# First attention block: q and k split once per batch and spread by one-pass matmuls; the remainder of the layer input formed by GpSimd alone

## What was changed

In the first block qkT is gone. The rope sum stays in rot[:, 0], and a new step "parts", once per batch for q and once for k, makes qk_hi (ACT, a rounding copy) and qk_lo (DVE, a subtraction). A pack is then two matmuls of F32R operands into one bank, selg[n, 0] times qk_hi and selg[n, 1] times qk_lo, and ACT alone drains it, straight into q_even or q_odd or (with the bias onesc) into k_all. lam and the 32 DVE instructions of line 869 are gone. selg has four times the elements (128 x 2048); it is loaded into the room of pT and rounded by POOL ahead of all of POOL's steps. yT gives way to oT.

In the layers both halves of xs_lo are on POOL, one behind the other; the 24 DVE instructions of line 922 are gone.

The input loads change too: x comes in four loads, one per batch, the first of them ahead of all; ten loads (the up and rope weights, the rope tables, bv, selg, onesc, wo_a) are issued by ACT, where before SP issued them all. The table of places is another one: the modulation no longer runs first, and many steps have a new number.

```diff
 PLACES_A = {
-    "pack": dict(tensor=-6.2, vector=-6.0, scalar=-6.0, gpsimd=-5.4),
+    "parts": dict(vector=-7.9, scalar=-7.9),
+    "pack": dict(tensor=-6.45, scalar=-6.45, gpsimd=-5.7),
...
 PLACES = {
-    "shift_parts": dict(vector=-0.05, gpsimd=-0.35),
+    "shift_parts": dict(gpsimd=-0.4),
-    "swap": dict(sync=0.45),
+    "swap": dict(sync=0.75),
...
 # PE, pack
-                pe.wait_ge(s_qk, nth_a["qk", b, n])
+                pe.wait_ge(s_selg, 1)
+                pe.wait_ge(s_qk_lo, nth_a["parts", b, n])
                 pe.wait_ge(*bank_a.free(*step))
-                engine.matmul(bk, selg[:, g, :], qkT[:, b % 2, n, :], start=True, stop=True).then_inc(fills, 1)
+                engine.matmul(bk, selg[:, n, 0, g, :], qk_hi[:, n, :], start=True, stop=False)
+                engine.matmul(bk, selg[:, n, 1, g, :], qk_lo[:, n, :], start=False, stop=True).then_inc(fills, 1)
...
 # DVE
-                engine.tensor_tensor(qkT[:, b % 2, n, :], rot[:, 0, :], rot[:, 2, :], ALU.add).then_inc(s_qk, 1)
+                engine.tensor_tensor(rot[:, 0, :], rot[:, 0, :], rot[:, 1, :], ALU.add).then_inc(s_qk, 1)
+            elif kind == "parts":
+                b, n = k
+                dve.wait_ge(s_qk_hi, nth_a[step])
+                engine.tensor_tensor(qk_lo[:, n, :], rot[:, 0, :], qk_hi[:, n, :].bitcast(F32), ALU.subtract).then_inc(s_qk_lo, 1)
...
-            elif kind == "pack":
...
-                engine.scalar_tensor_tensor(out=k_all[:, g % 2, :] if n else q3[b % 2][:, g, :], in0=hi[:, :].bitcast(F32),
-                                            scalar=lam[:, n:n + 1], in1=bk, op0=ALU.mult, op1=ALU.add).then_inc(empties, 1)
...
-            elif kind == "shift_parts":
-                f, = k
-                rows, late = halves[1]
-                hi_, lo_ = (w_[rows, f % NXS, WIN + late:] for w_ in (xs_hi, xs_lo))
-                dve.wait_ge(s_xhi, 2 * f + 2)
-                engine.tensor_tensor(lo_, rT[rows, f % B, 0:T - late], hi_.bitcast(F32), ALU.subtract).then_inc(s_xlo[1], 1)
...
 # ACT
+            elif kind == "parts":
+                b, n = k
+                act.wait_ge(s_qk, nth_a[step])
+                if b:
+                    act.wait_ge(*bank_a.full("pack", b - 1, n, NG - 1))
+                engine.copy(qk_hi[:, n, :], rot[:, 0, :]).then_inc(s_qk_hi, 1)
             elif kind == "pack":
...
-                engine.activation(hi[:, :], bk, ACT.Identity, bias=onesc[:, 0:1] if n else 0.0).then_inc(s_hi, 1)
+                if n:
+                    engine.activation(k_all[:, g % 2, :], bk, ACT.Identity, bias=onesc[:, 0:1]).then_inc(empties, 1)
+                else:
+                    engine.copy(q3[b % 2][:, g, :], bk).then_inc(empties, 1)
...
 # POOL, ahead of its first step
+        pool.wait_ge(s_a, 16 * 10)
+        engine.tensor_copy(selg[:, :, :, :, :].rearrange("p n w g m -> p (n w g m)"), selg_raw).then_inc(s_selg, 1)
...
-                rows, late = halves[0]
-                hi_, lo_ = (w_[rows, f % NXS, WIN + late:] for w_ in (xs_hi, xs_lo))
-                pool.wait_ge(s_xhi, 2 * f + 1)
-                engine.tensor_tensor(lo_, rT[rows, f % B, 0:T - late], hi_.bitcast(F32), ALU.subtract).then_inc(s_xlo[0], 1)
+                for j, (rows, late) in enumerate(halves):
+                    hi_, lo_ = (w_[rows, f % NXS, WIN + late:] for w_ in (xs_hi, xs_lo))
+                    pool.wait_ge(s_xhi, 2 * f + j + 1)
+                    engine.tensor_tensor(lo_, rT[rows, f % B, 0:T - late], hi_.bitcast(F32), ALU.subtract).then_inc(s_xlo, 1)
+                    pool.wait_ge(s_xlo, 2 * f + j + 1)
```

More of the change, by code:

```diff
@@ L155, in order_a @@
             put(8 * b + 0.8 * n, "qk", b, n)
+            put(8 * b + 0.8 * n, "parts", b, n)
         for g in range(NG):
@@ L168, in order_a @@
                     put(place + half + c / 2, "weighted", b, g, half, c)
-    start = [(-20.0, ("mod",))] * (engine in ("tensor", "vector", "scalar"))
-    return start + [(place, step) for place, _, step in sorted(timed)]
+    return [(place, step) for place, _, step in sorted(timed)]
 def tile(n):
@@ L361, in build @@
     ctkv = sb(sa, "ctkv", [AQ, T])
[L362 to L364 removed]
+    rot = sb(sa, "rot", [P, 2, T])
+    qk_hi = sb(sa, "qk_hi", [P, 2, T], F32R)
+    qk_lo = sb(sa, "qk_lo", [P, 2, T], F32R)
     k_all = sb(sa, "k_all", [P, 2, T], F32R)
@@ L431, in build @@
     for step in plan_a["scalar"]:
-        if step[0] in ("xT", "hT", "ct", "oT", "norm2", "rT"):
+        if step[0] in ("xT", "hT", "ct", "pack", "oT", "norm2", "rT"):
             bank_a.drain("act", *step)
     for step in plan_a["vector"]:
-        if step[0] in ("mod", "rope", "v", "pack", "maxima", "peaks", "divide", "proj"):
+        if step[0] in ("mod", "rope", "v", "maxima", "peaks", "divide", "proj"):
             bank_a.drain("dve", *step)
@@ L438, in build @@
     s_const = sem("s_const_loaded")
-    s_x = sem("s_x_loaded")
+    s_x = [sem(f"s_x{b}_loaded") for b in range(B)]
+    s_c, s_down = sem("s_c_loaded"), sem("s_wd_loaded")
     s_a = sem("s_weights_a_loaded")
@@ L571, in tensor @@
                 pe.wait_ge(s_mod, 3)
-                pe.wait_ge(s_x, 48)
+                pe.wait_ge(s_c, 32)
+                pe.wait_ge(*bank_a.free(*step))
                 for j in range(6):
@@ L1487, in constants @@
     c["ropes"] = np.ascontiguousarray(np.repeat(np.sin(r), 2, axis=1).T * sgn[:, None])
-    selg, onesc = np.zeros((P, NG, P), f), np.zeros((P, 1), f)
-    lam = np.zeros((P, 2), f)
-    for g in range(NG):
-        for h in range(AG):
-            for k in range(3):
-                for d in range(AD):
-                    selg[(AG * g + h) * AD + d, g, 32 * h + AD * k + d] = 1
-    for h in range(AG):
-        onesc[32 * h + 3 * AD, 0] = lam[32 * h + 3 * AD, 1] = 1
-        lam[32 * h + 2 * AD:32 * h + 3 * AD, 0] = -1
-        lam[32 * h + AD:32 * h + 2 * AD, 1] = -1
-    c.update(selg=selg, onesc=onesc, lam=lam)
+    selg, onesc = np.zeros((P, 2, 2, NG, P), f), np.zeros((P, 1), f)
+    blocks = (((0, 1), (2,)), ((0, 2), (1,)))
+    for g, h, d, n, part in itertools.product(range(NG), range(AG), range(AD), range(2), range(2)):
+        for k in blocks[n][part]:
+            selg[(AG * g + h) * AD + d, n, part, g, 32 * h + AD * k + d] = 1
+    onesc[3 * AD::32, 0] = 1
+    c.update(selg=selg, onesc=onesc)
     half = np.arange(0, DH, 2, dtype=f)
```

162 lines of the change are left out of this document (80 added, 82 removed).

## The program it belongs to

```python
# x: (4, 512, 128); 16 heads in both blocks
h = layernorm(x) * (1 + ca) + sa                     # sa, ca, ga, sb, cb, gb = silu(c) @ wmod
# first block: 16 heads of 8 features, full attention over 512 tokens
ct_q, ct_kv = h @ Wd_q + b, h @ Wd_kv + b            # 128 -> 64
query = ct_q @ Wu_q + b + rope(ct_q @ Wq_r + b)      # 128 features
key   = ct_kv @ Wu_k + b + rope(h @ Wk_r + b)
value = ct_kv @ Wu_v + b
attn  = softmax(query @ key.T / sqrt(144))           # per head, 512 x 512
x = x + ga * ((attn @ value) @ Wo + b)
h = layernorm(x) * (1 + cb) + sb
# second block: 6 layers on h
for i in range(6):
    t = shift_tokens(h)                              # upper 64 features one token later
    q, k, v = split(t @ Wqkv[i])                     # 16 heads of 64
    q, k = rotary(l2norm(q)), rotary(l2norm(k))      # windows of 32 tokens, each sees itself and the one before
    h = local_attention(q, k, v) @ Wo[i] + h
    t = shift_tokens(h)
    h = (a * gelu(gate)) @ W2[i] + h                 # a, gate = split(layernorm(t) @ W1[i])
x = x + gb * h
```

## Baseline

| | |
|---|---|
| time, median of 3 runs | 1975.84 us (1966.84 to 1978.34) |
| the profiled execution | 1975.51 us, its span 1973.7 us |
| mean granted TensorE clock | 0.990 |
| PE busy | 1808.0 us, 92% |
| DVE busy | 1682.5 us, 85% |
| POOL busy | 1272.3 us, 64% |
| ACT busy | 1190.9 us, 60% |
| first block, then six layers | about 0 to 360 us, then to 1973.7 us |

### Profiler output for the unedited kernel

The page is one execution under the profiler, slowest core; times in us unless marked ns, Lnnn a source line. Parts: engine busy times, 40 slices in busy tenths (PEclk is TensorE's granted clock), DMA queues, the critical chain, the costliest instruction groups (busy, mean ns, idle before and its releaser), DMA issues.

```text
span 1973.7 us, 49730 instructions
## 1 busy us (share of the span) xinstructions
PE 1808.0 (92%) x19284; PEld 1227.4 (62%) x19284; DVE 1682.5 (85%) x2794; ACT 1190.9 (60%) x2134; POOL 1272.3 (64%) x1650
## 2 busy tenths in 40 slices
PE   6999999789989999999999999999999999999986
PEld 2444444366666666666666676666666666676764
DVE  3777786799889989898999899998999899989982
ACT  1455566456666566656665666666656665666654
POOL 5112012577678777777876887767877778777761
PEclk9999999899999999999999999999999999999998
DMA  2000001345455555555555555545564546455552
GB/s 57 1 1 6 6 1 55 104 167 178 151 171 177 173 164 165 175 165 165 172 177 165 169 171 178 181 144 182 163 195 156 169 157 194 161 182 163 179 163 66
DMA packets 189287, 274.87 MB, mean 139 GB/s; under 512 B 23358, under 2 KB 85372, under 8 KB 188924
## 3 DMA queue, kind: packets, MB, share of 16 engines
q1 hardware_dynamic: 189052, 271.69, 42.4%
HBM read 71.33 MB, written 52.43 MB: 63 GB/s over the span
## 4 chain that ended last, share of the span: by engine, by line
DVE 37%; PE 34%; issue 10%; POOL 10%; ACT 8%; DMA 0%; SPq 0%; POOLq 0%; DVEq 0%; ACTq 0%
DVE turned L931 11%; DVE kz L951 11%; PE psum L558 4%; DVE rd L967 3%; PE psum L774 3%; PE psum L614 3%; PE psum L735 3%; POOL u L1313 3%; PE psum L637 3%; PE psum L560 2%; PE psum L559 2%; PE psum L746 2%; PE psum L714 2%; DVE smax L958 2%; PE psum L628 2%
## 5 line engine op out<-in xcount | busy, mean ns | idle before, releaser
L931 DVE SCALAR_TENSOR_TENSOR turned<-psum,vecs,tabs 128x1024 f32<-128x1024 f32 x384 | 487.9, 1271 | 18.4 <-POOL u L1313 6.8
L1108 ACT ACTIVATE sq<-psum 128x512 f32<-128x512 f32 x384 | 226.2, 589 | 112.3 <-PE psum L560 112.2
L1302 POOL TENSOR_TENSOR sdiff<-sdiff,rqs 128x512 f32<-128x512 f32 x192 | 201.1, 1047 | 126.9 <-DVE sdiff L963 121.2
L1313 POOL TENSOR_TENSOR qT<-turned,swapped 128x512 f32<-128x512 f32 x192 | 242.8, 1287 | 52.9 <-PE psum L714 50.7
L951 DVE TENSOR_TENSOR kz<-u,psum 64x512 f32<-64x512 f32 x384 | 259.4, 675 | 4.0 <-PE psum L702 0.7
L1313 POOL TENSOR_TENSOR u<-turned,swapped 128x512 f32<-128x512 f32 x192 | 242.1, 1282 | 14.6 <-DMA swapped<-turned 14.4
L1286 POOL TENSOR_TENSOR px<-px,rd 128x512 f32<-128x512 f32 x192 | 201.4, 1049 | 73.1 <-DVE rd L969 73.0
L558 PE MATMUL psum<-xs_hi,wqk_hi 128*128 128x512 f32 x384 | 183.6, 478 | 61.0 <-DVE turned L931 60.3
L735 PEld LDWEIGHTS psum<-pxT,v 128*64 128x64 f32 x6144 | 194.7, 138 | 69.5 <-issue 63.3
L735 PE MATMUL psum<-pxT,v 128*64 128x64 f32 x6144 | 221.2, 225 | 1.9 <-DMA pxT<-scratch 1.0
L746 PEld LDWEIGHTS psum<-onT,wo 128*128 128x128 f32 x1536 | 197.1, 191 | 21.4 <-issue 7.0
(11 more groups left out here) (182 smaller groups left out, 3710.2 us busy)
## 6 DMA issues: line engine op xcount, KB each, us to landing
swapped<-turned SPq DMA_DIRECT2D x384, 256.0 KB, 2.5
scratch<-pt SPq DMA_DIRECT2D x192, 256.0 KB, 2.2
pxT<-scratch SPq DMA_DIRECT2D x384, 128.0 KB, 2.9
v<-v SPq DMA_DIRECT2D x192, 192.0 KB, 2.5
w_raw<-in_wqkv SPq DMA_DIRECT2D x36, 256.0 KB, 3.1
v<-v SPq DMA_DIRECT2D x144, 64.0 KB, 2.2
wo<-in_wo SPq DMA_DIRECT2D x12, 256.0 KB, 3.3
w_raw<-in_w SPq DMA_DIRECT2D x12, 170.5 KB, 2.7
```

Source lines behind the costliest of these rows:

```text
L931: engine.scalar_tensor_tensor(out=turned[:, n % NROT, :, :], in0=both, scalar=vec(("ks" if which else "qs", i)), in1=tabs[:, 2 * which:2 * ...
L1108: engine.activation(sq[:, n % NSQ, :], bank(n % 2), ACT.Square).then_inc(s_sq, 1)
L1302: engine.tensor_tensor(sdiff[:, :, :], sdiff[:, :, :], r_, ALU.mult).then_inc(s_weigh, 1)
L1313: engine.tensor_tensor(u[:, n % GT, :] if which else qT[:, m_, :], turned[:, n % NROT, 0, :], swapped[:, n % NSWAP, :], ALU.add).then_inc( ...
```

## Expected

PE bounds the first block; PE and DVE are both nearly full in the layers. Terms -13.5 - 3 + 0 - 1.4 + 0.8 + 0 = -17.1 from 1975.5 gave 1958 us, its own range 1950 to 1966, overall range 1935 to 1974.

## Measured

Run time went down by 0.84%.

The changed kernel takes 1954.24 us (median of 6 runs, 1949.21 to 1960.44), the kernel before on the same chips 1969.15 (1966.84 to 1978.34). The ratio is 0.9916 [0.9887, 0.9945]. The forecast was 1958.

What follows compares the result with a forecast made beforehand.

Steps and rivals of the forecast that it cites:

- Packs and drain, -16.5: First block: shorter packs on PE save 0.9 a group, 13.5 us; draining by ACT alone saves 3 (ends 0 and 5.7).
- The parts, 0: First block: eight ACT copies and eight DVE subtractions, some 5.5 us on each engine, lie in slack and cost nothing.
- Start and first group, 0 and -1.4: Start: 1/sigma at 14.5 to 16.5, no change (ends -1 and +4); first group: shorter chain to the packs, -1.4.
- its mark for "wrong", 18: Start: POOL's first 1/sigma coming after 18 us would show the forecast wrong.
- The seam, +0.8: Between first block and layers: head tiles some 2 us later, projection's drain as much earlier; +0.8 (ends -1 and +3).
- xs_lo in the layers, 0: Layers: DVE loses 35 us of work but waits 1.5 longer at rT; 0 (ends -1.5 and +0.4 a pass).
- the layers gain too: Rival, layers: turned and the next stretch that DVE ends start earlier, 0.9 a pass, 21 us more; 1937, chance 0.21.
- The swap, 0 with an end of +9: Layers: swap issued 0.3 to 0.4 later, behind the copies of v; taken as 0, up to 9 us over 23 passes.
- the swap decides: Rival, layers: the later swap costs 0.4 a pass, 9 us, half of the first block's gain; 1967, chance 0.17.
- The slower rival: Rival, layers: swap behind ACT's drain of v delays POOL's u, 1.6 us a pass, 37 us; 1996, chance 0.05.
- the pack of 0.5 and k_all: First block, signs of being right: a pack takes 0.5 us on PE, and k_all is gone from PE's waits.
- passes shorter by half a microsecond or more: Layers, sign of being wrong: the forecast expected passes as long as before.

Runs made afterwards that it cites:

- first_only: The changed kernel with the old table of the layers and the second half of xs_lo on DVE again: 1961.4 us, ratio 0.9958 to the kernel before.
- pack_4pass: The changed kernel with each pack as one float32 matmul of qk_hi, qk_lo left out of the pack: 1962.94 us, ratio 0.9977 to the kernel before.
- before_again: The kernel before, unchanged, run for a second profile: 1968.43 us, ratio 0.999.
- layers_only: The kernel before with both halves of xs_lo on POOL and the new table of the layers: 1967.98 us, ratio 0.9987.
- xslo_split: The changed kernel with the second half of xs_lo back on DVE, new table kept: 1972.43 us, ratio 1.0023 to the kernel before.
- start2: The changed kernel with POOL's clearing memsets waiting for the modulation and selg rounded between the two: 1942.79 us, ratio 0.987 to the kernel before.
- the run seam: The changed kernel with the second block's head steps of the first pass at their old place in the order: 1950.86 us, ratio 0.9906.
- pool_old_order: first_only with both halves of xs_lo on POOL at the old number, -0.35, old table kept: 1960.02 us, ratio 0.9945 to the kernel before.
- selg_late: The changed kernel with POOL's rounding of selg moved behind its two memsets of the k tiles: 1954.91 us, ratio 0.9923 to the kernel before.
- start_swap: start2 with the swap's old number, so the swap is issued ahead of the copies of v: 1936.39 us, ratio 0.9841 to the kernel before.

## Review

### Why the prediction came out as it did, step by step

- **Packs and drain, -16.5: right in kind, near in size partly by luck.** A pack saves what was forecast, 0.9 for a group. At an equal clock (before and first_only) the stretch to the last weighted sum fell by 19.0 us, 16.8 in PE's busy time and 2.2 in its idle time: 2.5 more than forecast. Over all profiles it fell by 14, since the new kernels stand at TensorE's lower level for 10 to 25 us there and the old ones for 3 to 10, a term that the forecast does not have. pack_4pass puts 10 to 11 of the 14 on the pack's matmuls (13.5 forecast); the 3 of the drain are not shown, since the waits for k_all and q_even fell by 5.2 and those for xn and peaks rose by 5.7, near the end that the step had at 0.
- **The parts, 0: held.** qk_lo took 691 ns at least, 694 in the median, so "I add nothing" was wrong for three of the eight: those that ran while POOL copied k_all took 744, 1130 and 1122 ns (at 64.06, 131.41 and 208.33), the other five 691 to 694. That is the contention that the forecast weighed and put at nothing for the sum, which held: PE waited for qk_lo only in the first group.

```profile
L862 DVE TENSOR_TENSOR qk_lo<-rot,qk_hi x8: 691/694/1130, 33.1 to 217.1; 128x512 fp32r<-128x512 f32 x8
```

- **Start and first group, 0 and -1.4: came out at +0.7 to +4.4 by pairs of profiles.** The cast of selg took 1.89, not 2.5, but began at 15.96, since the loads ended late; 1/sigma came at 17.95, beyond the forecast's 14.5 to 16.5 and short of its mark for "wrong", 18. At 38.10 PE waited 2.70 for qk_lo. Against that, the q weights' matmuls ran faster in after, at 28.00, than in before, at 25.90:

```profile
28.00 2.81 PE L603 MATMUL psum<-ctq,wq 64*128 64x512 f32 x6 [0.86 <-ACT ctkv L1065]
```

```profile
25.90 5.45 PE L597 MATMUL psum<-ctq,wq 64*128 64x512 f32 x6 [0.86 <-ACT ctkv L1061]
```

  The same start gave first maxima at 46.8, 43.5 and 39.6 in before, before_again and layers_only, so +0.5 against before_again says nothing by itself. The first record of the clock stands at 43.4, 34.3 and 25.7 in these three. Pairs with like records say more: after (26.7) came 4.4 later than layers_only, xslo_split (34.8) 0.7 later than before_again. That 9 us lay open in the start, and that POOL's order sets them, start2 shows; the forecast did not look for it.
- **The seam, +0.8: came out at +4.2**, beyond its end of +3. The mechanism that the step named (the later head tiles) is not the cause, by the run seam. PE's busy time there grew by 4.9 with 10.2 us more at the lower clock; why the clock stood lower is open.
- **xs_lo in the layers, 0: the step that failed.** The layers measured -14.0 between the two profiles, -11.7 by the means, the late swap's cost included: -0.6 a pass, inside the step's ends (-1.5 and +0.4), but the term taken was 0. I cost it at nothing because DVE would wait 1.5 longer at rT. That took 0.96 of the 1.48; the rest ended the wait of PE for turned that stands right ahead of down in two passes of three. The step read one pass, of the minority. The rival "the layers gain too" named the right mechanism (turned starts earlier, the next stretch ends earlier) and a price of 0.9 a pass, where 0.6 came; I held against it that DVE already waits at rT, which is true and takes only two thirds. That POOL's second half must stand ahead of px, pool_old_order shows: otherwise three quarters of the gain go again (1303.8 against 1294.4, from 1307.0).
- **The swap, 0 with an end of +9: a cost of some 6 us**, from POOL's waits for swapped, 25 us more in sum, and PE's for rn behind them, some 3 to 6 more. The mechanism of "the swap decides" was at work, inside the end given. The slower rival was not: no 1.6 us a pass.
- **The sum.** Forecast -17.1, measured -14.9 by the medians and -19.8 between the profiles of before_again and after, of which the second is the fastest of its six. The forecast time of 1958 also set out from 1975.5, where the kernel before takes 1969.15 here: so the time came 4 us lower than forecast with a gain 2 us smaller. Of its own signs, the pack of 0.5 and k_all came, and so did one that it had listed as wrong, passes shorter by half a microsecond or more. The total is near because errors of opposite sign met: the layers 14 too little gain, the seam 3.4, the start with its first group 1.9, the first block 4.9 and the rest 1.1 too much, by the table: -14.0 + 11.3 = -2.7, the distance from -17.1 to -19.8.

### What to carry to other kernels

Where passes of a loop are laid out by a table, no single pass stands for them: list the wait in question over all passes, and read one of each kind, before costing a removed instruction at nothing. An instruction taken from a nearly full engine shifts only part of its time into that engine's next wait; the rest goes to whoever waits for what stands behind it. And move work onto an engine together with its place in that engine's order: the same instruction, one place later, gave back three quarters of its gain. Before a stretch of two profiles is compared, look how long TensorE's clock stood at its lower level in each: here 10 us more of it hid 4 us of the first block's gain.

### What the runs showed of the hardware

- **A small instruction of DVE held for a whole memset of POOL.** In selg_late, DVE's TENSOR_SCALAR of 128x4 lasted 6.36 us and ended with POOL's memset; the same took 0.17 in start_swap, where POOL stood idle. A later one of 128x8 lasted 3.44, again to the memset's end. The Trainium skill (SBUF — State Buffer, "Who interferes with whom") says that a VectorE instruction in a two-port mode and a GpSimd instruction lock each other out for the whole instruction, and counts tensor_scalar among those that can enter such a mode. The held instructions fit that rule, down to one of four elements a lane; in which mode they ran no trace here shows.
- **xs_lo on POOL alone is faster for each half.** 1176 ns in the median, against 1722 on POOL and 1477 on DVE when the halves ran side by side.

```profile
L1313 POOL TENSOR_TENSOR xs_lo<-rT,xs_hi x48: 1087/1176/1288, 335.1 to 1795.0; 64x512 fp32r<-64x512 f32 x24, 64x511 fp32r<-64x511 f32 x24
```

- **A subtraction of two SBUF tiles on DVE is slower beside POOL's copies, not beside its memset.** qk_lo took 1130 and 1122 ns beside copies in after, and 692 in start_swap (at 23.28) in the midst of a memset of 6.92 us (21.37 to 28.29).
- **The start varies from run to run.** The six matmuls of 64x512 above took 5.45 us in before and 2.81 in after, 0.91 and 0.47 each, a ratio near that of TensorE's two levels (1.2 and 2.4 GHz); the trace's first record of the granted clock, at the full level, stands behind them in before (43.4) and ahead of them in after (26.7). Three executions with the same code ahead of the first maxima had these 7.2 us apart (46.8 to 39.6).
